# Fillers of ones moved behind the weight product, and the order of work changed on four engines of a two-block attention kernel

### What does this kernel compute?

```python
# block 1: B, Ch, N = 8, 128, 1024
theta = conv1x1(x, theta_w, theta_b); phi = conv1x1(x, phi_w, phi_b); g = conv1x1(x, g_w, g_b)
attn = softmax(einsum('bcn,bcm->bnm', theta, phi), axis=-1)
y = einsum('bnm,bcm->bnc', attn, g).reshape(B, Ch, H, W)
z = (1.0 - w) * x + w * conv1x1(y, wz_w, wz_b)
# block 2: d_k = 16
q, k, v = Wq z + bq, Wk z + bk, Wv z + bv
att = softmax(einsum('bdi,bdj->bij', q, k) / sqrt(16), axis=-1)
out = gamma * einsum('bcj,bij->bci', v, att)
fused = Wf concat(out, z) + bf
```

### What does the change do?

The four lists are changed, and no function. On TensorE `warm 12` becomes `warm 11`, and a new `warm 2` stands between `tb` and `theta 0`. `g 0` and `theta 1` move ahead of the second score tile (`s0x 1 ...`), `ub` behind them; later `turn`, `pv0`, `z`, `qk`, `s1`, `ls` and `f` steps trade places with neighbours. `stay 13 0` becomes `stay 12 0`, `stay 4 3` becomes `stay 3 3`, and `stay 0 0` moves by two steps. The lists of the other engines are reordered: on ScalarE `thf` goes ahead of `x 0`, on VectorE `wu` and `xl 0` go ahead of `thl 0`, on GpSimd `shift 1` and `shift 2` go ahead of `v 3`.

```diff
 PE_ORDER = (
-    "warm 12, A, tb, theta 0, warm 3, s0x 0 0, s0x 0 1, s0x 0 2, s0x 0 3, s0x 1 0, s0x 1 1, ub, g 0, theta 1, s0x 1 "
-    "2, s0x 1 3, g 1, theta 2, g 2, theta 3, s0 2 0, turn 0 0, s0 2 1, turn 0 1, g 3, s0 3 0, s0 3 1, turn 1 0, turn "
+    "warm 11, A, tb, warm 2, theta 0, warm 3, s0x 0 0, s0x 0 1, s0x 0 2, s0x 0 3, g 0, theta 1, ub, s0x 1 0, s0x 1 "
+    "1, g 1, s0x 1 2, s0x 1 3, theta 2, theta 3, g 2, s0 2 0, s0 2 1, turn 0 0, turn 0 1, g 3, s0 3 0, s0 3 1, turn "
...
-    "yT 2, pv0 3 0, pv0 3 1, pv0 3 2, z 2, pv0 3 3, qk 1, yT 3, qk 2, v 0, qkr, qk 3, z 3, stay 0 0, v 1, s1 0 0, v "
-    "2, s1 0 1, stay 13 0, v 3, s1 1 0, s1 1 1, turn 8 0, s1 2 0, s1 2 1, stay 4 1, turn 8 1, s1 3 0, s1 3 1, s1 4 "
-    "0, turn 9 0, turn 9 1, s1 4 1, f 0, stay 4 3, s1 5 0, s1 5 1, pv1 0 0, rows 1, pv1 0 1, s1 6 0, ls 1 0, s1 6 1, "
+    "7 1, z 1, yT 2, pv0 3 0, pv0 3 1, pv0 3 2, z 2, pv0 3 3, qk 1, qkr, yT 3, qk 2, v 0, qk 3, z 3, v 1, s1 0 0, v "
+    "2, stay 0 0, s1 0 1, stay 12 0, v 3, s1 1 0, s1 1 1, turn 8 0, s1 2 0, s1 2 1, s1 3 0, stay 4 1, turn 8 1, s1 3 "
+    "1, turn 9 0, turn 9 1, s1 4 0, s1 4 1, f 0, stay 3 3, s1 5 0, s1 5 1, pv1 0 0, rows 1, pv1 0 1, s1 6 0, s1 6 1, "
...
 ACT_ORDER = (
-    "x 0, thf, thh 0, x 1, x 2, x 3, gh 0, thh 1, exp0 0, gh 1, thh 2, gh 2, thh 3, hi 0 0, exp0 1, hi 0 1, gh 3, "
+    "thf, x 0, thh 0, x 1, x 2, gh 0, x 3, thh 1, exp0 0, thh 2, thh 3, gh 1, gh 2, exp0 1, hi 0 0, gh 3, hi 0 1, "
...
 DVE_ORDER = (
-    "a, hb 0, thl 0, xl 0, wu, xl 1, xl 2, max0 0, hb 1, xl 3, gs, u 0, wzf, bias 0, gl 0, thl 1, max0 1, thl 2, gl "
+    "a, hb 0, wu, xl 0, thl 0, xl 1, xl 2, max0 0, hb 1, wzf, u 0, gl 0, xl 3, bias 0, thl 1, gs, max0 1, thl 2, "
...
 POOL_ORDER = (
-    "gb, res 0, wqk, res 1, res 2, res 3, late, resl, v 0, v 1, v 2, v 3, shift 1, shift 2, shift 3"
+    "gb, res 0, res 1, res 2, wqk, res 3, late, resl, v 0, v 1, v 2, shift 1, shift 2, v 3, shift 3"
```

### What does the profiler show before the change?

One profiled execution on the slowest core, in us unless ns is written; L12 is line 12 of the kernel. 1 busy time (PEld: TensorE's weight loads), 2 busy tenths in 40 slices (PEclk: granted clock), 3 DMA queues, 4 the chain that ended last, 5 costly groups with the idle time before them and its releaser, 6 DMA issues.

```text
span 81.1 us, 1553 instructions; the slowest of 8 cores (78.8 to 81.1 us)
## 1 busy us (share of the span) xinstructions
PE 75.8 (93%) x500; PEld 67.8 (84%) x500; DVE 58.8 (73%) x125; ACT 55.1 (68%) x116; POOL 21.9 (27%) x47
## 2 busy tenths in 40 slices
PE   4999999999999999999999899999899999899950
PEld 4978799677899888899999798977688889799930
DVE  1016199999996897886889477789964996999700
ACT  4217029698398598584955465499999999698720
POOL 5920106800002996006300005564020300600000
PEclk9999999999999999999999999999999999999999
DMA  1998500000000000000000000000000000000311
GB/s 19 200 169 225 204 2 0 0 0 8 0 0 4 0 0 0 0 4 0 8 0 0 0 0 0 8 0 0 0 0 0 0 0 0 8 0 0 129 65 65
DMA packets 1734, 2.27 MB, mean 28 GB/s; under 512 B 192, under 2 KB 1472, under 8 KB 1728
## 3 DMA queue, kind: packets, MB, share of 16 engines
q1 hardware_dynamic: 1728, 2.18, 10.3%
HBM read 1.66 MB, written 0.52 MB: 27 GB/s over the span
## 4 chain that ended last, share of the span: by engine, by line
PE 68%; issue 16%; POOL 6%; ACT 3%; DVE 3%; POOLq 0%
PE trans L444 10%; PE accum L455 4%; PE scores L317 4%; PE scores L422 4%; PE accum L456 4%; PE scores L325 4%; PE accum L457 4%; PE scores L319 4%; PE scores L318 4%; PE trans L391 3%; POOL v_lo L957 2%; PE trans L521 2%; DVE neg_max L834 2%; ACT probs L693 1%; PE misc L599 1%
## 5 line engine op out<-in xcount | busy, mean ns | idle before, releaser
L792 DVE TENSOR_TENSOR pt_lo<-trans,pt_hi 128x512 fp32r<-128x512 f32 x16 | 10.9, 684 | 2.5 <-ACT pt_hi L647 2.3
L647 ACT ACTIVATE pt_hi<-trans 128x512 fp32r<-128x512 f32 x16 | 9.5, 596 | 4.2 <-PE trans L444 4.0
L777 DVE TENSOR_REDUCE neg_max<-scores 128x1 f32<-128x1024 f32 x8 | 9.7, 1212 | 1.9 <-PE scores L422 1.9
L834 DVE TENSOR_REDUCE neg_max<-scores 128x1 f32<-128x1024 f32 x7 | 8.5, 1221 | 2.7 <-PE scores L536 2.6
L444 PE MATMUL trans<-ident,probs 128*128 128x128 f32 x64 | 9.7, 275 | 0.2 <-issue 0.2
L455 PE MATMUL accum<-pt_hi,g_hi 128*128 128x256 f32 x32 | 9.7, 303 | 0.0
L639 ACT ACTIVATE probs<-scores,exp_bias 128x1024 f32<-128x1024 f32 x8 | 8.9, 1112 | 1.0 <-DVE exp_bias L783 0.8
L456 PE MATMUL accum<-pt_lo,g_hi 128*128 128x256 f32 x32 | 9.0, 282 | 0.0
L457 PE MATMUL accum<-pt_hi,g_lo 128*128 128x256 f32 x32 | 9.0, 282 | 0.0
L444 PEld LDWEIGHTS trans<-ident,probs 128*128 128x128 f32 x64 | 7.2, 140 | 2.1 <-issue 1.6
L846 DVE TENSOR_TENSOR pt_lo<-late_full,pt_hi 128x512 fp32r<-128x512 f32 x12 | 8.0, 688 | 0.9 <-ACT pt_hi L717 0.5
(11 more groups left out here) (206 smaller groups left out, 199.1 us busy)
## 6 DMA issues: line engine op xcount, KB each, us to landing
x_raw<-x_tiles_dram SPq DMA_DIRECT2D x4, 128.0 KB, 3.5
residual<-x_image_dram SPq DMA_DIRECT2D x1, 512.0 KB, 6.7
out_dram<-o_sb SPq DMA_DIRECT2D x4, 128.0 KB, 1.8
rest<-w_rest_dram SPq DMA_DIRECT2D x1, 404.0 KB, 5.9
head<-w_head_dram SPq DMA_DIRECT2D x1, 129.0 KB, 2.2
wg<-w_g_dram SPq DMA_DIRECT2D x1, 64.0 KB, 3.5
```

Source lines behind the costliest of these rows:

```text
L647: nc.scalar.activation(pt_hi[:, p % 2, 4 * bank:4 * bank + 4, tile(i)], trans[:, bank, :].rearrange("p (n q) -> p n q", n=4), ACT.Copy).th ...
L777: nc.vector.tensor_reduce(neg_max[:, k:k + 1], scores[:, k % 2, :], AX.X, ALU.max, negate=True).then_inc(max_ready, 1)
L792: nc.vector.tensor_tensor(pt_lo[at], trans[:, bank, :].rearrange("p (n q) -> p n q", n=4), f(pt_hi[at]), ALU.subtract).then_inc(pt_lo_read ...
L834: nc.vector.tensor_reduce(neg_max[:, KT + j:KT + j + 1], score_buffer(j), AX.X, ALU.max, negate=True).then_inc(max_ready, 1)
```

### What were the times without the change?

| what | value |
|---|---|
| time, median of 3 runs | 83.07 us (83.04 to 83.16) |
| profiled execution, its own time | 82.9 us |
| profiled execution, span of the slowest core | 81.1 us |
| spans of the 8 cores in it | 78.8 to 81.1 us |
| TensorE matmul busy | 75.8 us, 93% of the span, 500 instructions |
| VectorE busy | 58.8 us (73%) |
| ScalarE busy | 55.1 us (68%) |
| GpSimd busy | 21.9 us (27%) |
| chain of waits, share of TensorE | 68% |

### What did the forecast say?

The prediction took TensorE to bound the kernel, with the spread between cores setting the metric apart from it. Its sum was 83.07 - 0.9 (first score tile) - 0.1, giving 82.1 us, range 81.3 to 83.1 us.

### Did it help?

Change in run time: -2.9%.

| | before | after |
|---|---|---|
| time, median | 83.06 us (82.96 to 83.16, 4 runs) | 80.68 us (80.58 to 80.78, 4 runs) |
| profiled execution, its own time | 82.9 us | 80.58 us |
| span of its slowest core | 81.1 us | 78.8 us |
| spans of its 8 cores | 78.8 to 81.1 us | 77.9 to 78.8 us |
| TensorE matmul busy, slowest core | 75.8 us | 73.8 us |

The ratio is 0.9714, 95% interval 0.9697 to 0.9731: 2.4 us faster.

The account below looks back on a forecast made before the run.

Parts of the forecast that it names:

- TensorE bounds the kernel, and the spread of the cores is made in the first score tile: Whole kernel: TensorE busy almost without gap from 1.04 us; first score tile 3.78 against 1.99 us, costing core 7 about 1.8 us.
- The stretch around the weight product was too thin for the clock to rise: Around A, before the scores: thin work kept the slow core at half pace; filled, no core spends all the tile so.
- The rise falls at another moment on each core, so the worst should still lose half, 0.9 us: First score tile, after filling: clock rises at differing moments, so the worst of eight cores still loses about half, 0.9 us.
- The reorderings are worth zero, and two fewer fillers at most 0.2 us: Other reorderings set at zero, plus or minus 0.3 us; two `stay` fillers fewer give at most 0.2 us.
- The other side: two fillers are too few: First score tile: one core still runs it all at half pace; with delayed score drains, 83.4 us; chance of slower 0.11.
- The other half of that case: Score drains: the new order makes them wait on TensorE by 0.3 us, part of the way to 83.4 us.

### Why was the prediction right in its mechanism and wrong in its size?

**The main cause.** The kernel went from 83.06 to 80.68 us. About 1.7 us of the 2.4 come from the fillers, matmuls of ones that nobody reads. Before, about one core in four (24 of 86) had a span of about 81.1 us instead of 79.2. On the two of them that were profiled, the full clock is on record only from 10.11 and 10.18 us on, and the whole first score tile ran at half pace, TensorE's 1.2 GHz level: 3.78 us instead of 1.99. The metric is the slowest of eight cores, so nearly every execution paid for it (13 of 14 had such a core). With only the two fillers put between the weight product and the first theta product (and one taken away ahead), 1 core of 56 had a span over 80 us, and the executions without such a core took 81.3 to 81.6 us. The other 0.7 us come from the new order of work, two fewer fillers further behind included: with the order alone the median core went from 79.2 to 78.5 us, while 12 of 48 cores still missed the rise. The two parts add up.

**TensorE bounds the kernel, and the spread of the cores is made in the first score tile.** Right. TensorE is busy for 94% of the slowest core's span after. The spans of the profiled execution lie between 77.9 and 78.8 us, and no core of 32 had over 78.9.

**The stretch around the weight product was too thin for the clock to rise.** Right where x is in time, and less exactly right on the place. Up to 6.46 us the slow cores ran the same products at the same times as core 6, which rose at 6.41 us; taking the fillers out of the changed kernel brought the 3.78 us back. With the old start of TensorE's list, the 24 profiled cores rose at 3.95 to 6.41 us (20 cores) or only at 10.11 to 10.65 us (4 cores). With two fillers more, 12 of 48 rose at 6.50 to 7.26 us, six of them with the fillers behind theta and the wait of 0.17 us for the weight product still open. So it is the amount of work around theta, and not that one gap, that decides while x is in time. The place counts too: with the fillers behind theta 7 of 50 cores had a span of 80 us or more, with the fillers ahead of it 2 of 116 over all kernels that have them there. The three of the seven that were profiled had theta waiting for x (with 0.77 us of waiting the tile took 2.98 us). Why the place matters was not tried.

**The rise falls at another moment on each core, so the worst should still lose half, 0.9 us.** The rise did fall at another moment on each core; this step failed in its size. I took the rise for evenly spread up to the end of the tile. The rows did not show that: before, six cores had tiles of 1.99 us and two of 3.78 us, with nothing between. After the change the latest rise of the profiled cores was at 6.84 us, on a tile that began at 6.36: it took 2.21 us, so it loses 0.2 us, and the tile's end on the latest core moved by 1.68 us instead of 0.9. Over all 32 profiled cores with the fillers ahead of theta, the longest tile was 2.42 us, but for one whose theta had waited for x (2.97 us). The two-valued durations before told that a miss costs the whole difference, 1.8 us; how much of it the fillers would give back could not be read from them.

**The reorderings are worth zero, and two fewer fillers at most 0.2 us.** This step failed too. They are worth 0.7 us together, about 0.3 of it ahead of the first product of probabilities and g. I had left the reorderings at zero since TensorE looked gapless; but 0.16 us of idle time ahead of transposes and a wait of 0.27 us for y copied out stood on its path and are gone, while 0.3 us of waiting for the row sums' inverse was exchanged for 0.4 us for VectorE's scaling. Beyond these waits, the stretches up to the fillers between the blocks became about 0.5 us shorter (0.31 + 0.58 less 0.43). Part of it has a place: the first product of a half score tile took 0.32 us from start to start right behind transposes and 0.23 us right behind another score product, and the new order has fewer such changes; the six such products ahead of the first product of probabilities and g took 1.63 us instead of 1.86. No run tried this alone, and about 0.3 us behind that product stay without a named cause. The last stretch, from those fillers on, became 0.13 us longer. The two fewer fillers are worth 0.12 us each by the timeline, which agrees with the 0.2 us.

**The other side: two fillers are too few.** It did not happen in 32 cores of the changed kernel. It can happen: with the fillers alone one core of 56 had 80.9 us, and that execution took 82.75 us; with the fillers and only the first part of the new order, a core whose theta had waited 0.36 us for x had 80.5 us. The other half of that case, an order that makes score drains wait, did not show: the slowest core's only new wait, for VectorE's scaling, is 0.4 us against 0.2, 0.3 and 0.3 us that went.

The Trainium skill, "TensorE: Matmul & The Clock Gate", section "Part 1: The HAM clock gate (the "warmup" mystery)", says that TensorE is throttled by default, that activity releases it, and that the watching runs freely and does not start anew with a kernel. The trace agrees: eight cores with the same stream up to 4.8 us rose at different moments (4.91 to 10.18 us), and other cores missed in other executions. The same page of the Trainium skill, section "Seeing it yourself", warns that clock events in a trace can be unreliable. In this case they fit the products: on core 7 before, a score product from 9.69 us took 0.70 us, where the same one on core 3 took 0.47, the next from 10.23 us took 0.27 us against 0.28 on core 3, and the full clock is on record from 10.18 us. What misleads is the clock column, which has 1.000 for the time before the first record too.

### What carries over to other kernels?

Where the metric is the slowest of several cores, look at the first long products core by core: durations near two values in a ratio near 2 (here 1.99 and 3.78 us) point at the clock, and the share of slow cores times the number of cores is how many to expect in one execution (here 24 of 86 times 8, 2.2; 13 of 14 executions had at least one). Try filling the thin places ahead of the first products that matter, waits and one-column products alike, with products that nobody reads, as long as the next real product starts no later. An engine that is 93% busy may still hold several tenths of a microsecond in waits of 0.2 to 0.3 us each; add them up on a core whose clock was in time.

### What did the runs show of the hardware that was not expected?

- The clock column did not show the slow start: core 7 before has 1.000 in every stretch although its tile took 3.78 us against 1.99 on core 3. Its trace has no clock record before 10.18 us, and the column counts such time as full clock. Durations of equal products do show it, and so does the moment of the first record.
- With the old start of TensorE's list (twelve fillers, none between the weight product and theta) the full clock came at 3.95 to 6.41 us on 20 profiled cores and at 10.11 to 10.65 us on four, and at no moment between.
- In the kernel before a missed rise cost the whole tile (3.78 us on both missed cores that were profiled), and the spans fall into two groups: 24 of 86 cores had 80.6 to 81.5 us, the rest 78.6 to 79.9. Where theta had waited for x, values between were seen (tiles of 2.51, 2.97, 2.98 and 3.54 us).
- The arrival of x from memory varies between cores of one execution by enough to hold theta back: 0.36, 0.49, 0.77 and 1.11 us on four profiled cores, each with a tile of 2.5 us or more, and 0.55 us on a fifth, whose tile took 1.99 us all the same. Of the 67 other profiled cores four had a tile of 2.5 us or more, all with the old start. A late x makes a slow tile likelier and does not force it.
